# Transposes by DMA for keys, queries, signs and tokens, and a new layout of the feed-forward part

### Which function is being tuned?

```python
def attention(q, k, v):                        # q 16x128x256; k = v = ctx 16x128x64
    scores = jnp.einsum('bkgsd,bktd->bkgst', qh, kh) * scale    # 8 key heads x 4 query heads each
    attn = jax.nn.softmax(scores, axis=-1)
    return jnp.einsum('bkgst,bktd->bkgsd', attn, vh)

def ffn(x):                                    # 256 -> 1024 -> 256
    hidden = relu(jnp.einsum('bsd,hd->bsh', x, sign(up_weight)) * up_scale)
    return jnp.einsum('bsh,dh->bsd', hidden, sign(down_weight)) * down_scale * output_scale

x = x + tanh(g_xattn[0]) * attention(layernorm(x), ctx, ctx)
x = x + tanh(g_ffn[0]) * ffn(layernorm(x))
```

### Which lines change?

From batch 2 on the stacked queries of a batch (128 x 2048, 512 KB) are transposed by one DMA on SP's queue, the keys of batches 4 to 15 by six DMAs of 256 KB, the signs by two of 256 KB (`UT`) and two of 256 KB (`DT`), and the tokens of each feed-forward group by two of 256 KB. The TensorE transposes and the copies out of PSUM for them are gone. `QT` and the banks for the scores are four deep instead of three. POOL takes over the normalisation and splitting of the tokens and the output additions (of all groups but the last). The first feed-forward group is laid into the last turns of the attention loop, its outputs are taken two batches at a time from two sets of banks, and the statistics of the second layer norm come earlier.

```diff
-        QT = [sb(f"QT{i}", [128, JP, G * 128], fp16) for i in range(3)]
+        QT = [sb(f"QT{i}", [128, JP, G * 128], fp16) for i in range(4)]
...
-        PS_ = [pb(f"PS{i}", [128, 512], fp32) for i in range(3)]
-        PQ = pb("PQ", [128, 512], fp32)
+        PSA = pb("PSA", [128, 1024], fp32)
+        PSB = pb("PSB", [128, 1024], fp32)
...
+            def stacked(b):                                  # on SP
+                sp.wait_ge(lo_ready, b + 2)
+                if b > 2:
+                    sp.wait_ge(qt_ld[0], 16 * (b - 2))
+                if b >= 4:
+                    sp.wait_ge(t_done, NC * (b - 4) + 8)
+                sp.dma_start_transpose(QT[b % 4][:, :, :].rearrange("p a (g n) -> p (a g) n", n=128),
+                                       QS[b % 2][:, :, :, :].rearrange(
+                                           "p h c r -> p (h c r)")).then_inc(qt_ld[0], 16)
...
+            for t in range(-1, B + 1):                       # on SP
+                if t == -1:
+                    stacked(2)
+                if has(t, 0):
+                    shifts(t, 1)
+                    if has(t, 3):
+                        stacked(t + 3)
+                if t == B - 2:
+                    tokens(0, 1)
+                if has(t, 1):
+                    shifts(t + 1, 0)
+                if -1 <= t <= 4:
+                    keys(t + 3)
+                if t in (8, 9):
+                    up_signs(t - 8)
+                if t in (12, 13):
+                    down_signs(t - 12)
+                if t == B - 3:
+                    tokens(0, 0)
...
             def high_queries(b):                             # on POOL
                 pool.wait_ge(q_ready, 2 * b + 2)
-                pool.wait_ge(qtr_done, 2 * b - 2)
+                if b < 4:
+                    pool.wait_ge(qtr_done, 2 * b - 2)
+                else:
+                    pool.wait_ge(qt_ld[0], 16 * (b - 3))
...
-                        if has(t, 3) and t > -2:             # on PE, each turn
-                            pe.wait_ge(qt_ready[1], t + 3)
-                            stack(t + 3, 0, PQh)
...
-                            stack(t + 3, 1, PQh)
                     if t == B - 2:
-                        if c in (1, 4, 5, 6):
-                            signs({1: 0, 4: 1, 5: 2, 6: 3}[c])
+                        if c in (1, 4, 6):
+                            up({1: 0, 4: 1, 6: 2}[c])
                         if c == 7:
-                            tokens(0, 0, True)
+                            down(0)
                     if t == B - 1:
+                        if c in (0, 3, 6):
+                            up(3 + c // 3)
+                        if c in (1, 4, 7):
+                            down(1 + c // 3)
...
-            for n in range(NG):
-                for k in range(HK + 2):
-                    if k < HK and not (n == 0 and k < 5):
-                        up(n, k)
-                    if k >= 2:
-                        if n < NG - 1 and k >= HK:
-                            tokens(n + 1, k - HK, False)
-                        down(n, k - 2)
+            for g in range(HK, NG * HK + 2):
+                if g < NG * HK:
+                    up(g)
+                down(g - 2)
```

More of the change, by code:

```diff
@@ L141, in flamingo_kernel @@
         k_tr = sem("k_tr")
-        k_out = [sem(f"k_out{i}") for i in range(B // 2)]
+        k_out = [sem(f"k_out{i}") for i in range(2)]
+        k_ld = [sem(f"k_ld{i}") for i in range(2, B // 2)]
         st_ready, mv_ready, ve_ready, rs_ready, nb_ready = (
@@ L147, in flamingo_kernel @@
         qtr_done, qt_ready = sem("qtr_done"), [sem(f"qt_ready{i}") for i in range(2)]
+        qt_ld = [sem(f"qt_ld{i}") for i in range(2)]
         s_done, max_done = sem("s_done"), sem("max_done")
@@ new lines, in keys, with shifts @@
+            def keys(i):
+                sp.wait_ge(k_twice, 2)
+                sp.dma_start_transpose(KTA[:, 2 * i:2 * i + 2, :].rearrange("p b (j n) -> p (b j) n", n=128),
+                                       KP[:, 2 * i * KVH:(2 * i + 2) * KVH, :, :].rearrange(
+                                           "p g o c -> p (g o c)")).then_inc(k_ld[i - 2], 16)
+            def shifts(b, hf):
+                sp.wait_ge(mt_ready, 2 * b + hf + 1)
+                sp.dma_start(QT[b % 4][ONE:128:32, 2 * hf:2 * hf + 2, :], MT[hf][:, :]).then_inc(m_ld[hf], 16)
@@ new lines, in up_signs, with down_signs, tokens @@
+            def up_signs(h):
+                sp.wait_ge(sign_done, 4)
+                sp.dma_start_transpose(UT[:, 4 * h:4 * h + 4, :, :].rearrange("p k c n -> p (k c) n"),
+                                       SU[:, 4 * h:4 * h + 4, :].rearrange("p k f -> p (k f)")).then_inc(ut_ld, 16)
+            def down_signs(c):
+                sp.wait_ge(sign_done, 8)
+                sp.dma_start_transpose(DT[:, c, :, :], SD[:, c, :]).then_inc(dt_ld, 16)
+            def tokens(n, p):
+                sp.wait_ge((xh_ready, xl_ready)[p], n + 1)
+                if n >= 2 and p == 0:
+                    sp.wait_ge(up_done, HK * (n - 1))
+                sp.dma_start_transpose(XT[n % 2][:, p, :, :, :].rearrange("p i c n -> p (i c) n"),
+                                       XH[:, p, :, :].rearrange("p i f -> p (i f)")).then_inc(xt_ld[p], 16)
@@ new lines, in _ @@
+            for p in range(2):
+                tokens(1, p)
+            for n in range(NG):
+                if n < 2:
+                    for p in range(2):
+                        tokens(n + 2, p)
+                for h in range(2):
+                    if n < NG - 1:
+                        sp.wait_ge(y_ready, 2 * n + h + 1)
+                    else:
+                        sp.wait_ge(y_last, h + 1)
+                    bs = slice(n * GB + 2 * h, n * GB + 2 * h + 2)
+                    sp.dma_start(out[bs, :, :].rearrange("b s f -> s b f"), X[:, bs, :]).then_inc(stored, 16)
@@ L275, in shift_halves, with root_group, apply_batches, high_group @@
                                         ALU.subtract).then_inc(mp_ready, 1)
+            def root_group(n):
+                r = slice(n * GB, n * GB + GB)
+                pool.wait_ge(ve2_ready, n + 1)
+                nc.gpsimd.tensor_tensor(RS2[:, r], VE2[:, r], HALF[:, 0:GB], ALU.pow).then_inc(rs2_ready, 1)
+            def apply_batches(n, i0, i1):
+                pool.wait_ge(rs2_ready, n + 1)
+                for i in range(i0, i1):
+                    b = n * GB + i
+                    last = nc.gpsimd.tensor_scalar(XN[:, i, :], X[:, b, :], MV2[:, b, 0:1], RS2[:, b:b + 1],
+                                                   ALU.subtract, ALU.mult)
+                last.then_inc(xn_ready, 1)
+            def high_group(n):
+                pool.wait_ge(xn_ready, 2 * n + 2)
+                if n:
+                    pool.wait_ge(xt_ld[0], 16 * n)
+                nc.gpsimd.tensor_copy(XH[:, 0, :, :], XN[:, :, :]).then_inc(xh_ready, 1)
+            def low_group(n):
+                pool.wait_ge(xh_ready, n + 1)
+                if n:
+                    pool.wait_ge(xt_ld[1], 16 * n)
+                nc.gpsimd.tensor_tensor(XH[:, 1, :, :], XN[:, :, :], XH[:, 0, :, :], ALU.subtract).then_inc(xl_ready, 1)
+            def add_outputs(n, h):
+                pool.wait_ge(ys_ready, 2 * n + h + 1)
+                xi = X[:, n * GB + 2 * h:n * GB + 2 * h + 2, :]
+                nc.gpsimd.tensor_tensor(xi, xi, YS[:, 2 * h:2 * h + 2, :], ALU.add).then_inc(y_ready, 1)
             inverse_roots(0)
@@ L305, in _ @@
                     high_queries(t + 4)
+                if has(t, 1):
+                    shift_halves(t + 1, 1)
+                if has(t, -2):
+                    add_attention(t - 2)
                 if t == -1:
@@ L311, in _ @@
                     low_queries(t + 4, slice(0, QH))
-                if t == B - 3:
-                    pool.wait_ge(ve2_ready, 1)
-                    nc.gpsimd.tensor_tensor(RS2[:, :], VE2[:, :], HALF[:, 0:GB], ALU.pow).then_inc(rs2_ready, 1)
-            add_attention(B - 1)
-            for n in range(1, NG):
-                pool.wait_ge(ve2_ready, n + 1)
-                nc.gpsimd.tensor_tensor(RS2[:, :], VE2[:, :], HALF[:, 0:GB], ALU.pow).then_inc(rs2_ready, 1)
+                if t == B - 6:
+                    root_group(0)
+                if t == B - 4:
+                    apply_batches(0, 0, 2)
+                    apply_batches(0, 2, 4)
+                    high_group(0)
+                if t == B - 3:
+                    low_group(0)
+                if t == B - 2:
+                    root_group(1)
+                    apply_batches(1, 0, 2)
+                    apply_batches(1, 2, 4)
+                if t == B - 1:
+                    high_group(1)
+                    low_group(1)
+            add_attention(B - 1)
+            for n in range(NG - 1):
+                if n < NG - 2:
+                    root_group(n + 2)
+                    apply_batches(n + 2, 0, 2)
```

(231 more changed lines are left out.)

179 lines of the change are left out of this document (58 added, 121 removed).

### Where does the old version spend its time?

How to read it: one execution, slowest core, us unless ns; L and a number is a source line. 1 busy time by engine, 2 the same in 40 slices (tenths; PEclk the granted TensorE clock), 3 DMA queues, 4 the chain that set the end, 5 groups by cost and what they waited for, 6 DMA issues and landing times.

```text
span 223.7 us, 4972 instructions
## 1 busy us (share of the span) xinstructions
PE 192.9 (86%) x1809; PEld 113.9 (51%) x1809; DVE 183.4 (82%) x410; ACT 150.3 (67%) x253; POOL 98.9 (44%) x208
## 2 busy tenths in 40 slices
PE   5567969896798999999999865999789899899991
PEld 5535634453454556555555432433456466565661
DVE  7999878559999999999999997346849978978445
ACT  3375655984988798888889864349443883783760
POOL 3539776545688788888887150110310200200000
PEclk9999976999999999999999999699999999999998
DMA  4993000000000000000000000000000200201102
GB/s 99 294 360 120 1 1 4 4 6 1 1 6 1 6 3 6 6 4 4 3 6 4 4 3 1 4 1 0 3 0 0 94 3 19 76 3 47 48 3 94
DMA packets 10616, 7.54 MB, mean 34 GB/s; under 512 B 5088, under 2 KB 10336, under 8 KB 10592
## 3 DMA queue, kind: packets, MB, share of 16 engines
q1 hardware_dynamic: 8832, 6.95, 9.7%
q10 hardware_dynamic: 1760, 0.27, 0.8%
HBM read 4.86 MB, written 2.10 MB: 31 GB/s over the span
## 4 chain that ended last, share of the span: by engine, by line
PE 56%; DVE 29%; issue 6%; ACT 5%; POOL 2%; DMA 1%; ACTq 0%; DVEq 0%; POOLq 0%
PE PO L820 12%; PE PT L806 8%; PE PS L792 7%; DVE NM L598 7%; PE PQ L776 6%; PE PS L892 6%; PE PT L983 4%; PE PX L828 3%; DVE HP L592 3%; DVE YS L739 2%; DVE X L743 2%; DVE ST L558 2%; PE PO L983 2%; PE PX L983 2%; PE PX L841 2%
## 5 line engine op out<-in xcount | busy, mean ns | idle before, releaser
L426 ACT ACTIVATE P<-PT 128x512 f32<-128x512 f32 x128 | 72.4, 598 | 31.1 <-PE PT L806 29.9
L598 DVE TENSOR_REDUCE NM<-PS 128x4 f32<-128x512 f32 x128 | 83.9, 676 | 2.7 <-PE PS L792 1.8
L792 PE MATMUL PS<-KTA,QT 64*128 64x128 bf16 x512 | 46.7, 228 | 6.3 <-DVE NM L598 6.3
L806 PE MATMUL PT<-QT,KTA 64*128 64x512 f16 x128 | 44.8, 393 | 1.5 <-ACT P L426 1.5
L820 PE MATMUL PO<-P,VA 128*32 128x512 f32 x256 | 35.8, 632 | 0.0
L792 PEld LDWEIGHTS PS<-KTA,QT 64*128 64x128 f16 x512 | 29.1, 98 | 10.6 <-DVE NM L598 5.8
L892 PE MATMUL PS<-XT,UT 128*128 128x512 f16 x128 | 32.0, 380 | 0.0
L592 DVE TENSOR_TENSOR HP<-HF,HP 128x512 f16<-128x512 f32 x32 | 22.0, 688 | 11.9 <-ACT HP L399 11.7
L390 ACT ACTIVATE HF<-PS,UN 128x512 f32<-128x512 f32 x29 | 20.0, 689 | 16.7 <-PE PS L892 14.9
L258 POOL TENSOR_TENSOR X<-X,AO 128x128 f32<-128x128 f32 x32 | 13.9, 456 | 38.8 <-DVE AO L624 38.8
L806 PEld LDWEIGHTS PT<-QT,KTA 64*128 64x128 bf16 x128 | 11.9, 94 | 34.2 <-ACT P L426 17.0
(11 more groups left out here) (111 smaller groups left out, 271.1 us busy)
## 6 DMA issues: line engine op xcount, KB each, us to landing
out<-X SPq DMA_DIRECT2D x16, 128.0 KB, 1.7
X<-in_x SPq DMA_DIRECT2D x3, 512.0 KB, 10.1
UW<-in_L_ffn_up_weight SPq DMA_DIRECT2D x1, 1024.0 KB, 9.9
DW<-in_L_ffn_down_weight SPq DMA_DIRECT2D x1, 1024.0 KB, 9.9
QT<-MT SPq DMA_DIRECT2D x32, 8.0 KB
CTX<-in_ctx SPq DMA_DIRECT2D x1, 384.0 KB, 6.4
X<-in_x SPq DMA_DIRECT2D x1, 384.0 KB, 7.2
X<-in_x ACTq DMA_DIRECT2D x1, 128.0 KB, 2.6
```

Of the source, the lines that this page charges most:

```text
L426: nc.scalar.activation(P[t % 2][:, c, :], PT_[c % 2][:, :], ACT.Exp, scale=SCALE).then_inc(exp_done, 1)
L598: nc.vector.tensor_reduce(NM[b % 2][:, c // 4, c % 2, c // 2 % 2, :], PS_[u % 3][:, :].rearrange("p (g t) -> p g t", g=G), AX.X, ALU.max, ...
L792: last = nc.tensor.matmul(PS_[u % 3][:, g * 128:(g + 1) * 128], QT[b % 3][rows, c // 2, g * 128:(g + 1) * 128], KTA[rows, b, c // 2 * 128: ...
L806: nc.tensor.matmul(PT_[c % 2][:, :], KTA[rows, b, c // 2 * 128:c // 2 * 128 + 128], QT[b % 3][rows, c // 2, :], start=True, stop=True).the ...
```

### How fast was the old version?

| | |
|---|---|
| median of 3 runs | 226.52 us (226.06 to 227.83) |
| profiled execution: its own time, its span | 225.59 us, 223.7 us |
| busy, share of the span: PE / DVE / ACT / POOL | 86% / 82% / 67% / 44% |
| chain that ended last | PE 56%, DVE 29%, issue 6%, ACT 5%, POOL 2%, DMA 1% |

### Faster or slower?

Run time went down by 8.3%.

The kernel after takes 208.64 us (median of 4 runs, 206.47 to 211.71) against 226.29 us: a ratio of 0.9175, with a 95% interval of 0.9102 to 0.9249. The ratio is taken over the fast runs alone, without the slow one of 211.71 us, so it is not the quotient of the two medians. The profiled execution has a span of 207.0 us.

A forecast was written before the change was run, and what follows sets the result against it. The prediction took DVE and POOL to bound a steady batch at about 6.0 us. It summed 226.5 - 7.7 (batches) - 13 (ending) + 3 (queueing) = 208.8 us, and predicted 209 us, range 198 to 228.

The forecast's parts named there:

- steady batches of 6.0 instead of 6.53 us: Attention loop: with query transposes off TensorE, each of some 14 batches takes 0.55 us less, 7.7 us in all.
- the ending: First token normalisation to last matmul: 85.7 us holding 66.5 us of work; with 6 us left in gaps, saves 13 us.
- queueing on SP: SP's DMA queue: 8 KB shifts stand behind 512 KB transposes, with 256 KB of keys in turns -1 to 4; costs 3 us.
- The next bound: Attention loop: TensorE falls to about 5.4 us a batch, DVE 5.8, POOL 5.55 plus semaphore gaps; bound about 6.0 us.
- The batch of 8.5 us: Opposite case: a transposing DMA holds the queue, shifts land late; 14 batches cost 27.6 us more, total 241 us.
- the prediction's starting point: Start of the ending's count: first token normalisation at 132.57 us, 85.7 us before the last matmul at 218.24 us.
- 6 us of gaps: Ending: idle time expected to remain beside 66.5 us of work, mostly around the first feed-forward group.

### Why was the prediction right in its total and wrong in most of its terms?

The total was forecast as 209 us and came out at 208.64. Term by term the sum was this: 7.7 us from steady batches of 6.0 instead of 6.53 us, 13 us from the ending, and 3 us lost to queueing on SP. The first two came out far smaller, the third can't be read off any run by itself, and a gain without a term fills the gap; that the total came out is luck. The main cause of the measured gain is the one that had no term: the keys' transposes leaving TensorE in the first turns. With that alone put into the kernel before it took 219.47 us instead of 226.88, 7.4 us of the 17.7. With the queries' transposes moved to DMA as well it took 217.70 us. The remaining 9 us or so are the rest of the change together, which no run takes apart as a whole; the stages below show where they lie.

**The first turns.** The keys were counted only as 256 KB more in the queue. What they did to the loop before was a row of eight TensorE transposes and a copy on ACT or DVE for each pair of batches, in turns that were being filled. By `queries_back(3)` the kernel after is 11.8 us ahead: 6.4 with the keys alone, 8.8 with keys and queries. The remaining 3.0 us there are the rest of the change (the signs' ACT passes moved to later turns, four score banks, the order on POOL); no run splits them.

**The steady batch.** "The next bound is therefore about 6.0 us, set by DVE and POOL" named the next engines but left out a ring. With keys and queries by DMA and the rest as before a batch still took 6.53 us, with TensorE idle for 0.8 us of it: sums, ACT's copy of them, the next sums, an exponential. Moving the second half of the sums from step 2 to step 3 opened it (POOL's ring of 6.06 us was then the chain, and a batch took 6.4 us on the mean), and four score banks in its place changed nothing. The kernel after, which has both and POOL's new order, runs at 5.97 us. Its own chain, 61 to 74 us, is TensorE and waits for ACT:

```profile
61.27 0.59 PE PX L911 x4
...
62.40 1.00 PE PO L903 x8
...
65.61 0.61 ACT P L565
...
67.23 0.59 PE PX L911 x4
```

DVE is busy there for 23.5 of 24.0 us, so it leaves little more to win, as the prediction had it. What the step from 6.4 to 5.97 us is due to was not tried. The second error here is the count: 0.56 us a batch was multiplied by 14, but the steady state lasts from about batch 3 to batch 8. Four such batches give 2.1 us.

**The queue on SP.** The price of 3 us was for the 8 KB shift that stands behind a 512 KB transpose in one queue. The waits of the kernel after show it (us in total, how often, the longest):

```profile
PE PT L890 <- DMA QT<-MT: 2.5, 3, 1.6
```

TensorE's matmuls stood idle for 2.5 us in three waits for a shift to land, and two landings (2.74 us from 75.67 us on, 2.50 from 81.76 on) are on the chain. The kernel before has no such wait, nor has the one with only the keys by DMA. The batch with the first wait still took 5.97 us, the next two with a wait 6.08 and 6.89 us (the last with DVE's statistics in it too), so what the waits cost the total is not shown, and no run takes the queueing away. With the queries in two DMAs of 256 KB the waits grew to 5.1 us and the time did not (208.08 us). The price of 3 us was thus near to what can be seen, but what it stood for in the total stays open. A 512 KB transpose lands in 4.3 us. The rate is seen in the DMA view of the kernel after, 60 to 80 us in 40 slices:

```profile
DMA  9600059999600000049999500000049999700000
GB/s 209 127 0 15 1 111 214 215 218 203 137 0 0 0 0 16 0 103 213 213 220 204 112 0 0 0 12 4 0 94 217 212 218 207 167 0 0 0 15 2
```

In a burst the 16 engines are 90% busy or more and move 203 to 220 GB/s, and for about half of the time they stand still. The batch of 8.5 us that the prediction feared if shifts landed late did not come. The Trainium skill, "DMA: Bandwidth & Descriptors", section "Latency and other measured facts", has 261 GB/s for a transpose whose middle dimension isn't contiguous; the trace here shows less, and it decides.

**The ending.** It was to save 13 us and saved half of that. From the event next to the prediction's starting point, `queries_back(12)`, to the end are 89.0 us before and 82.5 us after, 6.5 us; and 3.8 us were lost in the five batches ahead of it (35.6 us before, 39.3 after), so that both together give 2.7 us. Most of that loss, 3.0 us, lies in the four batches to `queries_back(11)`. There the chain leaves TensorE for DVE, which now has the second layer norm's statistics (`ST`) between its row maxima (`NM`):

```profile
88.22 1.27 DVE NM L718 x2
89.49 0.34 DVE ST L675
...
91.47 0.33 DVE ST L675
```

In the kernel before the same statistics are on the chain too, but from 123.98 us on. So moving them earlier seems to have moved their cost and not removed it; no run shows that by itself. Behind them TensorE ran at the lower clock for a while (below).

The prediction counted TensorE's work and 6 us of gaps. The gaps were larger, and three causes of them can be read:

- POOL, which was given the normalisation, stands in the ring of the shifts. The four `XN` instructions of the first group took 4.85 us, and TensorE then waited 2.85 us for POOL; moved to DVE, that batch took 5.87 instead of 10.02 us and the kernel 205.61 us.
- The first `up` waits for the tokens' second DMA. It was issued at 124.22 us, these DMAs take 3.1 us to land, and the chain has 2.44 us without work before the `up` at 127.59, whose weight load waited for that DMA.
- DVE waits for POOL. The timeline of the kernel after in the feed-forward part:

```profile
165.81 2.13 POOL L387 TENSOR_TENSOR XH<-XN,XH 128x1024 f16<-128x1024 f32 x1
165.87 4.29 DVE L688 TENSOR_TENSOR HP<-HF,HP 128x512 f16<-128x512 f32 x2 [1.04 <-ACT HP L542]
```

The longest `HP` took 2.61 us, where the range before was 0.68 to 0.69; it begins 0.06 us after POOL's 2.13 us operation and ends 0.54 us after that one's end, a little less than its own length. The means, 1033 ns against 688 over 32 instructions, add 10.6 us of DVE time, and two of the long ones are on the chain. The Trainium skill, "SBUF — State Buffer", section "Who interferes with whom", says that a DVE instruction with two SBUF inputs contends with a POOL instruction that reads SBUF. It calls the pair of ports that the two share an exclusive lock. The trace agrees, 2.61 us beside 2.13.

The clock took a share that was not forecast either. The busy time by stretch has, for the kernel after:

```profile
core 0: us, PE busy (x) PEld busy (x) DVE busy (x) ACT busy (x) POOL busy (x), PEclk, DMA share, GB/s
...
96.00:100.00 4.00, 2.34 (x25) 1.17 (x17) 3.96 (x8) 1.73 (x4) 3.25 (x4) 0.85 0.01 2
100.00:104.00 4.00, 4.00 (x30) 2.17 (x27) 3.12 (x7) 2.17 (x4) 2.15 (x6) 0.50 0.60 114
...
124.00:128.00 4.00, 1.55 (x12) 0.68 (x8) 2.11 (x5) 1.20 (x3) 0.46 (x3) 0.76 0.50 95
128.00:132.00 4.00, 4.00 (x16) 0.82 (x14) 0.75 (x1) 1.74 (x4) 0.00 (x0) 0.50 0.01 2
```

Both stretches at 0.50, which is 1.2 GHz, come behind 4 us in which TensorE was busy for 2.34 and 1.55 us. So little work alone doesn't account for the fall: from 88 to 92 us TensorE was busy for 2.25 us, and the clock stayed at 1.00 in that stretch and the next. Four `up` matmuls took 1.86 us in the second, where they take 0.86 at full clock. The kernel before has its two low stretches elsewhere, so this is no pure loss of the change.

The last stage, behind the last `queries_back`, took 53.4 us instead of 64.7. Most of that is work moved and not saved: the stage ahead now holds three `up` and six `down` products more, about 7.8 us at 0.86 and 0.87 us each (an estimate from their rows at full clock), and it grew by 8.7 us. What is left may be the groups' boundaries, which no longer stop for tokens turned on TensorE and four output passes; no run shows that alone.

### What carries over to other kernels?

Taking work off the busiest engine gives no more than the next ring allows, and a ring through several engines is not found by adding up busy times: follow the chain for one period and ask which waits close on themselves without the part that goes. Split a gain by stage before believing a total, and price the turns in which a loop fills as well as the steady ones. When work moves to an idle engine, ask whether that engine stands in the ring and whether its operations hold up a neighbour's.

### What did the runs show of the hardware?

On the median a transposing DMA from SBUF to SBUF landed in 3.0 to 3.5 us for 256 KB and in 4.3 us for 512 KB, and moved 203 to 220 GB/s in its burst. At one of 512 KB each 6 us the steady batches took 5.97 us, but TensorE waited for the 8 KB copies in the same queue three times, 2.5 us in all, where it never did without the queries' transposes. The same normalisation of 128x256 f32 took 1.22 us on POOL at the least and 0.41 us on DVE on the median. A small DVE `tensor_scalar` (`CS`, 128x256) took 1.57 us instead of 0.41 while POOL ran a 1.64 us operation that began 0.22 us earlier.
